# First stage of an attention and feed-forward kernel: other load order, Wq in pieces, K of the first tile ahead of Q, scales from sums of squares

**Profiler page.** The page is one execution under the profiler, slowest core; times in us unless marked ns, Lnnn a source line. Parts: engine busy times, 40 slices in busy tenths (PEclk is TensorE's granted clock), DMA queues, the critical chain, the costliest instruction groups (busy, mean ns, idle before and its releaser), DMA issues.

```text
span 192.5 us, 3507 instructions; the slowest of 8 cores (189.0 to 192.5 us)
## 1 busy us (share of the span) xinstructions
PE 159.1 (83%) x1345; PEld 90.8 (47%) x1345; DVE 130.5 (68%) x244; ACT 122.1 (63%) x143; POOL 93.2 (48%) x120
## 2 busy tenths in 40 slices
PE   0189899997999999886997969999989684969993
PEld 0133457755544564443655535443463451457771
DVE  4892953794468978696289905655988978599511
ACT  2070269559893871968697775799999999406020
POOL 3500690057911893968906940728737732321220
PEclk9999999999999999999999999999999996696999
DMA  7997999996000000000000532000000010010101
GB/s 181 257 316 274 393 259 267 313 357 228 0 5 0 3 2 0 3 0 0 3 0 3 218 104 119 0 0 0 3 0 0 2 53 5 0 54 0 54 4 54
DMA packets 4328, 17.03 MB, mean 88 GB/s; under 512 B 844, under 2 KB 844, under 8 KB 2776
## 3 DMA queue, kind: packets, MB, share of 16 engines
q1 hardware_dynamic: 4168, 16.80, 27.1%
q10 hardware_dynamic: 144, 0.00, 0.0%
HBM read 15.76 MB, written 1.05 MB: 87 GB/s over the span
## 4 chain that ended last, share of the span: by engine, by line
PE 44%; ACT 19%; DVE 18%; issue 8%; POOL 8%; DMA 2%; ACTq 0%; POOLq 0%; DVEq 0%
PE bank L282 15%; PE bank L501 7%; DVE neg_max L1077 6%; PE bank L509 4%; ACT stage L726 4%; PE bank L408 3%; PE bank L360 3%; PE bank L347 3%; POOL rope_mem L898 3%; ACT xn_mem L743 2%; ACT L726 2%; DMA posT<-in_pos 2%; PE bank L488 2%; ACT stage L721 2%; ACT pv_mem L703 1%
## 5 line engine op out<-in xcount | busy, mean ns | idle before, releaser
L703 ACT ACTIVATE pv_mem<-bank,e_scale 128x1024 f32<-128x1024 f32 x16 | 17.8, 1114 | 12.7 <-PE bank L388 12.6
L1077 DVE TENSOR_REDUCE neg_max<-bank 128x8 f32<-128x1024 f32 x16 | 19.6, 1222 | 9.3 <-PE bank L360 9.3
L509 PE MATMUL bank<-identf 128*128 128x128 f32 x178 | 23.7, 284 | 0.0
L509 PEld LDWEIGHTS bank<-identf 128*128 128x128 f32 x178 | 21.9, 196 | 0.8
L898 POOL TENSOR_TENSOR rope_mem<-rope_mem 128x512 f32<-128x512 f32 x8 | 10.0, 1273 | 21.9 <-DVE rope_mem L1065 21.9
L501 PE MATMUL bank<-w2T,zqT_mem 128*128 128x512 bf16 x64 | 17.7, 440 | 3.5 <-ACT zqT_mem L759 3.5
L282 PE MATMUL bank<-Wq_sb,xT 128*128 128x512 f32 x32 | 19.0, 714 | 1.6 <-ACT xT L676 1.6
L282 PE MATMUL bank<-Wkv_sb,cT 128*128 128x512 f32 x32 | 16.8, 620 | 0.8 <-DVE neg_max L1077 0.8
L282 PE MATMUL bank<-Wo_sb,aT 128*128 128x512 f32 x32 | 16.8, 620 | 0.0
L476 PE MATMUL bank<-w1T,xqT 128*128 128x512 bf16 x64 | 16.6, 382 | 0.0
L882 POOL TENSOR_SCALAR stage<-stage,sw 128x2048 f32<-128x2048 f32 x7 | 14.3, 2058 | 0.2
(11 more groups left out here) (198 smaller groups left out, 365.7 us busy)
## 6 DMA issues: line engine op xcount, KB each, us to landing
stage<-in_w1T SPq DMA_DIRECT2D x4, 1024.0 KB, 15.3
stage<-in_w2T SPq DMA_DIRECT2D x3, 1024.0 KB, 26.5
rows<-in_x SPq DMA_DIRECT2D x4, 256.0 KB, 10.0
Wq_sb<-in_Wq SPq DMA_DIRECT2D x1, 1024.0 KB, 6.9
Wkv_sb<-in_Wkv SPq DMA_DIRECT2D x2, 512.0 KB, 9.9
Wo_sb<-in_Wout SPq DMA_DIRECT2D x1, 1024.0 KB, 20.3
w2T<-in_w2T SPq DMA_DIRECT2D x1, 1024.0 KB, 28.6
stage<-in_ln_g SPq DMA_DIRECT2D x1, 1024.0 KB, 5.7
```

What stands on the lines that cost most here:

```text
L509: pe.matmul(where[:, 0:P], identf[:, :], identf[:, :], start=True, stop=True)
L703: act.activation(probs[j % 2], shifted_octet, ACT.Exp, scale=e_scale[:, t:t + 1]).then_inc(s_exp, 1)
L1077: dve.tensor_reduce(neg_max[:, 8 * j:8 * j + 8], score_octet.rearrange("p i (a n) -> p (i a) n", n=P), AX_X, ALU.max, negate=True).then_in ...
```

**Old kernel.**

- median of 3 runs: 194.44 us (193.75 to 194.61)
- the profiled execution's own time: 194.31 us
- its span on the slowest core (core 0); range over the cores: 192.5 us; 189.0 to 192.5 us
- busy: TensorE, VectorE, ScalarE, GpSimd: 159.1, 130.5, 122.1, 93.2 us
- mean granted TensorE clock, core 0: 0.973 (0.6 to 0.9 in three of 40 slices near 163 to 178 us)
- loads in 0 to 50 us: 13.70 MB, 274 GB/s in the mean
- TensorE busy, 0 to 10 / 10 to 20 / 20 to 30 / 30 to 39.3 us: 0.94 / 8.85 / 9.17 / 8.42 us
- VectorE busy, the same stretches: 6.94 / 5.93 / 6.44 / 6.14 us
- chain that ended last: PE 44%, ACT 19%, DVE 18%, issue 8%, POOL 8%, DMA 2%

**Reference program.**

```python
def apply_axial_rope(x, pos):                     # x1, x2: pairs within an axis's half of a head
    ang = pos[..., :, None] * freqs
    out = stack([x1 * cos(ang) - x2 * sin(ang), x1 * sin(ang) + x2 * cos(ang)], axis=-1)
def xattn(x, ctx, pos, Wq, Wkv, Wout, bout):      # 32 heads of 16
    q = x @ Wq
    k, v = split(ctx @ Wkv, 2, axis=-1)
    q, k = apply_axial_rope(q, pos), apply_axial_rope(k, pos)
    w = softmax(einsum('bqhd,bkhd->bhqk', q, k) / sqrt(16))
    return einsum('bhqk,bkhd->bqhd', w, v).reshape(b, n, 512) @ Wout + bout
def ffn(x, w1, b1, ln_g, ln_b, w2, b2):           # bitlinear158: rms norm, 8-bit rows, weights -1, 0, 1 by mean|w|
    h = gelu(silu(bitlinear158(x, w1, b1)))
    return bitlinear158(layer_norm(h, ln_g, ln_b), w2, b2)
# x 32x128x512, ctx 32x128x256, pos 32x128x2; Wq 512x512, Wkv 256x1024, w1 2048x512, w2 512x2048; all f32
x = x + tanh(g_xattn) * xattn(layernorm(x), ctx, pos, ...)
x = x + tanh(g_ffn) * ffn(layernorm(x), ...)
```

**Change tried.** Wkv's K part and the context of tile 0 are loaded first, then x of tile 0, then Wq in four pieces, each with its own semaphore; the other tiles' context and the V part follow. The scales now come from sums of squares, which ScalarE takes piece by piece and TensorE adds across partitions by a product with ones; VectorE halves the exponent to get a power of two. K of tile 0 is projected, rotated, split and stacked ahead of Q; VectorE instead of GpSimd adds its rotated parts, and Q's low half is VectorE's too. The angles for sine and cosine are reduced in one sequence of double width. Tile 0's scores alternate between two pairs of PSUM banks, and the 128x128 products with the identity (`awake`) between them are gone. Q and K of tile 1 are projected around tile 0's scores. `chunk_sum(3)` moves behind tile 0's exponentials, and the cutting of b1 from the second round to the first.

```diff
+                sp.dma_start(Wkv_sb[:, :, 0:D], Wkv[:, :, 0:D]).then_inc(s_mat[1], 16)
+                sp.dma_start(cT[:, 0, :, :], ctxT[:, 0, :, :]).then_inc(s_ctx, 16)
                 sp.dma_start(rows[:, 0, :], x[0, :, :]).then_inc(s_x[0], 16)
-                sp.dma_start(Wq_sb[:, :, :], Wq).then_inc(s_mat[0], 16)
-                sp.dma_start(cT[:, :, :, :], ctxT).then_inc(s_ctx, 16)
-                sp.dma_start(Wkv_sb[:, :, 0:D], Wkv[:, :, 0:D]).then_inc(s_mat[1], 16)
+                for c in range(KD):
+                    sp.dma_start(Wq_sb[:, c, :], Wq[:, c, :]).then_inc(s_wq[c], 16)
+                sp.dma_start(cT[:, 1:NT, :, :], ctxT[:, 1:NT, :, :]).then_inc(s_ctx_rest, 16)
+                sp.dma_start(Wkv_sb[:, :, D:2 * D], Wkv[:, :, D:2 * D]).then_inc(s_mat[3], 16)
                 sp.dma_start(rows[:, 1, :], x[1, :, :]).then_inc(s_x[1], 16)
-                sp.dma_start(Wkv_sb[:, :, D:2 * D], Wkv[:, :, D:2 * D]).then_inc(s_mat[3], 16)
...
+                def first_queries():
+                    def squares_summed(c):
+                        pe.wait_ge(s_wsq, 3 + c)
+                        ins = pe.matmul(norms_q, ones[:, :], ssq[:, 1 + NT + c:2 + NT + c], start=(c == 0),
+                                        stop=(c == KD - 1))
+                        if c == KD - 1:
+                            ins.then_inc(s_norms[1], 1)
+                    pe.wait_ge(s_xT, 1)
+                    for c in range(KD):
+                        if c == KD - 1:
+                            squares_summed(c - 1)
+                            squares_summed(c)
+                        pe.wait_ge(s_wq[c], 16)
+                        ins = pe.matmul(q_bank[0][:, :], xT[:, c, :], Wq_sb[:, c, :], start=(c == 0),
+                                        stop=(c == KD - 1))
+                        if 0 < c < KD - 1:
+                            squares_summed(c - 1)
+                    ins.then_inc(s_q, 1)
...
+                def norms_of_keys():
+                    pe.wait_ge(s_wsq, 2)
+                    pe.matmul(norms_k, ones[:, :], ssq[:, 0:2], start=True, stop=True).then_inc(s_norms[0], 1)
+                def norms_of_context():
+                    pe.wait_ge(s_wsq, 2 + KD + NT - 1)
+                    pe.matmul(norms_c, ones[:, :], ssq[:, 2:1 + NT], start=True, stop=True).then_inc(s_norms[2], 1)
...
+                    elif t == 0:
+                        at_least(pe, s_max, j - 1)
                     else:
                         pe.wait_ge(s_max, t * NOC + j)
+                    octet = first_octets[j] if t == 0 else score_octet
...
                 keys_next = keys(0)
                 some(keys_next, 1)
-                maxima_of_weights_transposed()
-                maxima_of_weights_everywhere()
+                norms_of_keys()
                 some(keys_next, 99)
+                rows_transposed(0)
+                first_queries()
+                stack_chunk(0, 2)
+                norms_of_context()
+                stack_chunk(0, 3)
                 some(values(0), 99)
-                rows_transposed(1)
-                some(queries(1), 99)
+                awake(3, bO[0])
                 stack_chunk(0, 0)
                 stack_chunk(0, 1)
-                keys_next = keys(1)
-                some(keys_next, 1)
-                stack_chunk(0, 2)
-                some(keys_next, 99)
-                stack_chunk(0, 3)
-                awake(4, bS[0])
-                for j in range(NOC):
-                    score(0, j)
-                    awake(4 if j < 3 else 8, bS[0])
+                rows_transposed(1)
+                score(0, 0)
+                score(0, 1)
+                queries_next, second_keys = queries(1), keys(1)
+                some(queries_next, 1)
+                score(0, 2)
+                some(queries_next, 1)
+                score(0, 3)
+                some(queries_next, 99)
                 maxima_transposed(0)
+                some(second_keys, 1)
...
+                    else:
+                        some(second_keys, 99)
...
+                def key_weights_squared():
+                    act.wait_ge(s_mat[1], 16)
+                    act.activation(square_junk[:, 0:WHERE_W].rearrange("p (c n) -> p c n", c=KC), Wkv_sb[:, :, 0:D],
+                                   ACT.Square, accum_out=ssq[:, 0:1]).then_inc(s_wsq, 1)
+                def query_weights_squared(c):
+                    act.wait_ge(s_wq[c], 16)
+                    act.activation(square_junk[:, WHERE_W + D * c:WHERE_W + D * c + D], Wq_sb[:, c, :], ACT.Square,
+                                   accum_out=ssq[:, 1 + NT + c:2 + NT + c]).then_inc(s_wsq, 1)
+                def context_squared(t):
+                    act.wait_ge(s_ctx if t == 0 else s_ctx_rest, 16)
+                    act.activation(square_junk[:, WHERE_C + KC * P * t:WHERE_C + KC * P * (t + 1)],
+                                   cT[:, t, :, :].rearrange("p c n -> p (c n)"), ACT.Square,
+                                   accum_out=ssq[:, 1 + t:2 + t]).then_inc(s_wsq, 1)
+                act.wait_ge(s_consts, 5)
+                fetch_table(ACT.Sin, 0)
+                key_weights_squared()
+                context_squared(0)
+                act.wait_ge(s_red, 1)
+                act.activation(sinT[:, :, :, 1], red, ACT.Sin).then_inc(s_trig, 1)
+                act.activation(sinT[:, :, :, 0], red, ACT.Sin, scale=-1.0).then_inc(s_trig, 1)
+                act.activation(cosT[:, :, :], redc, ACT.Sin).then_inc(s_trig, 1)
+                query_weights_squared(0)
+                query_weights_squared(1)
                 rows_out(0)
-                act.wait_ge(s_red, 1)
-                act.activation(sinT[:, :, :, 1], red[:, :, :], ACT.Sin).then_inc(s_trig, 1)
-                act.activation(sinT[:, :, :, 0], red[:, :, :], ACT.Sin, scale=-1.0).then_inc(s_trig, 1)
-                act.activation(cosT[:, :, :], redc[:, :, :], ACT.Sin).then_inc(s_trig, 1)
-                fetch_table(ACT.Exp)
+                query_weights_squared(2)
+                query_weights_squared(3)
+                high_half(0, 1)
+                for t in range(1, NT):
+                    context_squared(t)
+                stack_out(0, 2)
+                first_high_half()
+                stack_out(0, 0)
+                rows_out(1)
                 values(0)
-                rows_out(1)
-                high_half(0, 0)
-                high_half(0, 1)
-                stack_out(0, 0)
-                stack_out(0, 2)
+                fetch_table(ACT.Exp, 1)
                 act.wait_ge(s_gates, 16 * 2)
                 act.activation(tgate[:, :], gates[:, :], ACT.Tanh).then_inc(s_trig, 1)
                 chunk_sum(0)
                 chunk_sum(1)
-                chunk_sum(3)
...
                     if b == 0:
+                        chunk_sum(3)
                         chunk_sum(4)
...
                 deviations(0, 1)
                 normalised(0)
-                for n in range(2):
-                    pool.memset(halves[n][:, :, 3, :], 0.0).then_inc(s_zero, 1)
+                low_half(0, 1)
                 deviations(1, 2)
                 normalised(1)
-                rotated(0, 0)
-                rotated(0, 1)
-                low_half(0, 0)
-                low_half(0, 1)
                 deviations(2, 3)
...
+                trig = Steps(dve, s_trigstep, 0)
+                trig.then(dve.memset(shifts[:, 0, :], 0.0))
+                trig.then(dve.memset(shifts[:, 1, :], float(np.pi / 2)))
                 dve.wait_ge(s_pos, 16)
-                trig = Steps(dve, s_trigstep, 0)
                 for j in range(HALF):
                     freq = float(np.float32(ROPE_BASE) ** np.float32(-j / HALF))
                     trig.then(dve.tensor_scalar(ang[:, :, j::HALF], posT[:, :, :], freq, None, ALU.mult))
+                turns = float(1 / (2 * np.pi))
+                trig.then(dve.tensor_tensor(turn, ang_twice, shifts, ALU.add))
+                trig.then(dve.tensor_scalar(turn, turn, turns, ROUND, ALU.mult, ALU.add))
+                trig.then(dve.tensor_scalar(turn, turn, ROUND, None, ALU.subtract))
+                trig.then(dve.scalar_tensor_tensor(both, turn, -TWO_PI_HI, ang_twice, ALU.mult, ALU.add))
+                trig.then(dve.scalar_tensor_tensor(both, turn, -TWO_PI_LO, both, ALU.mult, ALU.add))
+                trig.then(dve.tensor_tensor(both, both, shifts, ALU.add))
+                lim = 3.1415925
+                dve.tensor_scalar(both, both, lim, -lim, ALU.min, ALU.max).then_inc(s_red, 1)
+                statistics(0)
+                tab = Steps(dve, s_tab, 0)
+                def powers_over_norms(src, cols, unit):
+                    power, inverse = norm_pow[:, cols], norm_rec[:, cols]
+                    tab.then(dve.tensor_scalar(power.bitcast(U32), src.bitcast(U32), 1, EXPONENT,
+                                               ALU.logical_shift_right, ALU.bitwise_and))
```

(132 more changed lines are left out.)

97 lines of the change are left out of this document (49 added, 48 removed).

**Predicted.** Tile 0's serial first stage was taken as the bound: 5.5 + 4.5 + 1.3 - 0.6 = 10.7 us gained, less downstream losses of 0.7, 0.3 and 0.5, net about 9.2, hence 185.2 us, between 182.3 and 189.0.

**Outcome.** New time over old: 0.9715, so faster.

The kernel after the change takes 189.14 us (median of 4 runs, 187.57 to 189.60) against 194.53 us before: a ratio of 0.9715, 95% interval 0.9652 to 0.9778. That is 5.4 us less; the forecast was 9.2 us less and a range that ended at 189.0.

The account below looks back on a forecast made before the run.

Parts of the forecast that it names:

- Q's rotation at 15.6 us: Tile 0's first stage: scales from squares summed while Wq lands let Q's rotation start at about 15.6, 5.5 us earlier.
- loading x third: First loads: x of tile 0 comes third instead of first, put at a cost of 1 us.
- the query product: Tile 0 on TensorE: the query product should end near 15.4 us instead of 14.3, because x is loaded later.
- 4.5 + 1.3 - 0.6: Rotation to mT: 4.5 us saved to first row maximum, 1.3 on the four maxima, 0.6 lost to three scale steps.
- the K tables: Tile 1: cutting the K tables for tiles 1 to 3 now precedes its K rotation, costing 0.7 us.
- The last load: Last weight piece lands at 48.1 us, its sum ends near 50.2, tying with tile 1's first exponential at 50.1; 0.3 allowed.
- The third sum: ScalarE: the third weight sum of 2.1 us, moved behind tile 0's exponentials, fits in 3.13 us of idle time.

Follow-up runs that it names:

- Two further kernels with the same first loads: Kernel after the change with b1's cutting put back in the second round, 188.34 us; the same changed kernel with TensorE kept busy from the start, 189.06 us.
- the two kernels with further edits: Changed kernel with x first, b1 cut in round 2, K tables before tile 1's Q rotation, 189.53 us; also with the last weight sum a round later, 186.91.
- the last kernel: Changed kernel with x first, b1 cut in round 2, K tables before tile 1's Q rotation, last weight sum one round later: 186.91 us, ratio 0.9624.

**Why the prediction was right in direction and too large in size.**

The main cause of the gain is the first stage: tile 0's transposed maxima, mT, come at 30.55 us instead of 38.56 in the mean of the cores. Of these 8.0 us, 5.8 lie behind Q's rotation (12.26 us to mT instead of 18.02, the same on every core), where K is already rotated, split and stacked and the scores have two pairs of banks. Only 2.25 us come from an earlier rotation. The first round, from tile 0's mT to tile 1's, then gives 2.4 us back, which leaves 5.6, and 5.4 were measured.

Point by point:

- The prediction put Q's rotation at 15.6 us, 5.5 earlier than on core 0 before, and allowed 1 us for loading x third. This step failed, and it is the largest miss. The rotation began at 16.5 us on the best core, 18.3 in the mean and 21.9 on the slowest. x's statistics began 2.5 us later than before in the mean and 4.1 later on core 0, where 1 us was allowed, and from them to the rotation 9.9 us passed in the mean where the prediction's own terms leave 8.8 (15.6 - 5.85 - 1). Loading x first again brought x back to 6.3 to 6.8 us, but gained only 0.45 us in the mean at mT, because K's products stand first in TensorE's program and their loads then came last. What limits the start is that all first loads have to be there.
- One term of that step was misread from the page before as well: the query product ended at 17.6 us (10.93 + 6.67), not at 14.3. Two errors partly cancelled: its eight passes, which took 5.3 to 6.7 us before, took 4.2 us after the change on seven of eight cores (1.98 for the first four and 1.10 for each further two), which had not been reckoned.
- On the slowest core the first four passes of the product took 3.78 us instead of the 1.98 of seven others, and the next two 1.72 instead of 1.10: 2.4 us in all, and the distance from x's statistics to the rotation was 12.2 us instead of 9.2 to 10.0. That is TensorE at the lower of its two levels, 1.2 GHz against 2.4 GHz, though the granted clock's column says 1.00 in both. With TensorE kept busy from 3.6 us on (2.7 on one core), all eight cores took 1.98; and in that kernel two K passes of the same size took 2.08 us where the column says 0.50 and 1.08 where it says 1.00. The Trainium skill (TensorE: Matmul & The Clock Gate, Part 1) gives a 512-column multiplication 426.7 ns at the lower level and 215.7 at the upper, a factor of 2.0; here it is 3.78 / 1.98 = 1.9.
- From the rotation to mT the prediction took off 4.5 + 1.3 - 0.6 = 5.2 us. Measured: 5.8 on every core. This step held, part by part: to the first row maximum 6.56 us instead of 10.82, 4.3 less (4.5 forecast); the four maxima 4.6 us instead of 6.4, 1.8 less (1.3 forecast); what follows them 0.3 more (0.6 forecast). No run took back any one of the edits in this stretch, so what each of them is worth is not shown.
- For tile 1 it allowed 0.7 us, for the K tables. The loss was 2.4. The cause it named cost nothing: with the tables moved ahead of the rotations the distance fell by 0.05 us more. The cutting of b1 between tile 1's maxima cost 1.40 us (it went when the cutting was put back), and the prediction had left it out. The other 1.0 us is, as far as the traces show, tile 1's K product, moved to both sides of tile 0's first shifted scores, which delays the second exponential by 0.9 us, and ScalarE goes without a gap from there.
- The last load: predicted to land at 48.1 us, from core 0, and to tie. It lands at 51.2 us in the mean before the change (48.1 to 54.3) and 51.3 after it (49.7 to 53.3). The change itself met this floor without loss: on three cores tile 1's first exponential followed at once on the last load's sum, but the distance between tile 1's and tile 2's mT stayed at 24.55 on every core. Once x was first, b1 cut in the second round and the tables moved, five cores waited, for up to 1.2 us in that distance (189.53 us for the kernel); with the last weight sum moved one round later as well the distance was 24.55 again and the kernel took 186.91 us.
- The third sum behind tile 0's exponentials fitted, as predicted: with b1 back in its place the round was within 1.0 us of what it was before, and the K product accounts for that.

Left open: what makes the first loads slower and uneven from core to core. In the first 12 us 2.63 MB a core came before the change and 2.13 after it. Two further kernels with the same first loads had 1.92 and 2.38, so the 2.35 with one load for Wq says nothing; x first had 2.51, and 2.29 and 2.52 in the two kernels with further edits. One load for Wq and x first were not tried together.

**What to carry to other kernels.**

When a chain is shortened, look on every core for what arrives at a fixed time: the loads' end does not move with the computing, and one core's landing time (48.1 us, against 54.3 on another) says little about the slowest. Work that is moved "into idle time" is to be laid beside the engine that paces that stretch: 3.9 us of operations between four row maxima cost 1.4 us. And where one operand's preparation is moved ahead of another's, look at what its loads push back: here x came 2.5 us later in the mean, and the rotation 2.25 us earlier instead of 5.5.

**What the runs showed that was not expected.**

- Where TensorE had stood still for 3.3 to 3.8 us behind the sum of the last load (core 3 with b1 cut back in the second round, core 6 with TensorE kept busy at the start), the granted clock fell, to 0.64 from 57 to 60 us on the one and 0.50 from 60 to 64 us on the other. These two cores have the longest distances from tile 1's to tile 2's mT, 29.6 and 30.1 us; a third that waited for its last load (core 0 with b1 cut back), where the column stays at 1.00, had 26.6. So a late load can cost more than the wait for it.
- A VectorE operation of 128x24 between SBUF tiles took 1.22 us and ended when GpSimd's sum of 128x512 did (35.77 to 36.99; GpSimd 35.68 to 36.95); with GpSimd idle it took 0.18. The subtraction of 128x512 in b1's cutting took 1.65 us beside GpSimd's additions.
- For one order of work the distances between the tiles' mT agree to 0.04 us on all eight cores and over kernels, wherever no load is waited for, so an effect of 0.1 us is plain in them where the time of a run varies by over 1 us.
- The part behind tile 3's mT took 84.8 to 88.0 us from core to core in one execution (the last kernel), with granted clocks of 1.000 and 0.972 at the ends: this spread is as large as most effects looked for here.
